# Causal mask of the second score pass: from TensorE's matmuls to selects on GpSimd

## The chip, the cores and the metric

The kernel runs on the 8 cores of one Trainium2 chip, one sequence of the batch per core, with nothing exchanged between cores. The time of a run is that of the slowest core, in microseconds of the device. Before the change it was 536.94 us, the median of three runs (536.41 to 539.37).

## The reference, cut to what matters

One transformer layer over x of shape (8, 1024, 256), 16 heads of 16, then a mixture of 16 experts with 8 chosen, and one shared expert. The part that the change touches is causal attention:

```python
w = jnp.einsum('bhqd,bhkd->bhqk', q, k) / dk
mask = jnp.tril(jnp.ones((S, S), dtype=x.dtype))
w = w * mask - NEG_BIG * (1.0 - mask)
w = jax.nn.softmax(w, axis=-1)
attn = jnp.einsum('bhqk,bhkd->bhqd', w, v)
```

What follows is a projection, a layer norm, a residual sum, the router, and the experts.

## The kernel before, in words

**Halves.** The 16 heads are four groups of four; the 1024 queries are two tiles of 512. A "half" n is a group with a query tile: (0,0), (0,1), (1,0), (2,0), (3,0), (1,1), (2,1), (3,1) for n = 0 to 7, written (group, tile). A half of tile 0 sees 4 key blocks of 128 keys, one of tile 1 sees 8. Over all halves that is 48 key blocks. In the last four of each half (all four for tile 0, keys 4 to 7 for tile 1) the block lies on the diagonal, so that some of its keys come after some of its queries: 32 of the 48.

**Two passes.** The first pass (steps "first") multiplies queries by keys so that VectorE can take each query's maximum (L863). The maxima are transposed ("maxima", L1201), negated and split in two parts on VectorE ("negate", L884 and L886), and GpSimd writes them by four small DMAs as extra rows of the query stack (`place_maxima`, L634). The second pass (steps "second") multiplies the other way round, keys on the partitions and queries along the row, with the maximum subtracted by those extra rows. ScalarE takes the exponential into one of three buffers `pt` (L994, in a row of 512, 384, 256 or 128 queries), and TensorE multiplies by the values ("values", L1192, which waits for the exponentials of its key block). Both passes add the causal mask in PSUM: after the score of each head of a diagonal block, `scores` issues one more 128x128 matmul (L1097) that adds -4e10 above the diagonal. In the trace those of the first pass read `banks<-mask,ident_r`, those of the second `banks<-ident_r,mask`, 128 of each. A unit with 256 queries or fewer holds two heads, a wider one holds one.

**After the values.** ScalarE copies the sums out of PSUM ("collect", L1008), GpSimd fetches their denominators by a DMA ("gather", L625), VectorE inverts them ("inverse", L776), GpSimd splits the inverses in three bfloat16 parts ("parts", L615 and L618), SyncE lays them out by head ("part_rows", L556), TensorE spreads them ("norm", L1115), VectorE multiplies ("scale", L780), ScalarE rounds ("halves", L980) and GpSimd makes the rest ("low", L640). `collect` of half n waits until `low` of half n-2 is done, as `attn_raw` has two buffers.

**The order.** `attention_schedule` writes one list of steps for all engines. Each first or second unit, and a few others, takes one unit of its clock; one first unit goes between second units at a pace that the planner sets. Everything else is due at a distance in units after what it follows: values 3 units after the last second unit of their key block, `inverse` 12 and `norm` 30 units after the last values of a half, and after `norm` of half 4 (the last of tile 0) the steps of the first token tile by the list `WAY`: project, moments, znorm, residual, transpose, round, route, tanh, by_token, choose. Every engine works through its own steps in the order of that list and waits by semaphores. Of 160 first and 160 second units, numbered by that clock, the first second unit is unit 38, the last first unit is unit 302, and the units from there to 348 are second units with the last steps of the first token tile between them. Seven PSUM banks go round among the units; the exponential of key block k waits for the values of key block k-3. The experts follow, in an order of their own.

**GpSimd** fills the stacks by memsets at the start (L605), and then goes through the list for `place_maxima`, `gather`, `parts`, `low`, the roots of the layer norms and the application of the second one (`x1norm`, L306 to L324).

Of the kernel before, what the change touches and what calls it, by code (L numbers as in the profile page):

```python
# [7 lines left out]
ALU = mybir.AluOpType  # L8
# [9 lines left out]
P = 128  # L18
EPS = 1e-5
S, D, H, DH = 1024, 256, 16, 16  # L20
TILE = 512
NT = S // TILE
SUB = TILE // P
# [4 lines left out]
PAIRS = HG // 2  # L28
# [19 lines left out]
PROBS = 3  # L48
# [4 lines left out]
HALVES = [(0, 0), (0, 1)] + [(g, qh) for qh in range(NT) for g in range(1, NG)]  # L53
# [4 lines left out]
def keys(qh):  # L58

    return SUB * (qh + 1)  # L60


def key_count(n, j=0):

    return sum(keys(qh) for _, qh in HALVES[:n]) + j
# [28 lines left out]
           for par in heads_of(width(qh, j))]  # L94


def first_count(n):

    return sum(f[0] <= n for f in FIRSTS)


def second_count(n, j):

    return sum(f[:2] <= (n, j) for f in SECONDS)
# [26 lines left out]
def attention_schedule():  # L131
# [5 lines left out]


    TO_MAXIMA, ROUND_TRIP = 3, 14
    TO_INVERSE, TO_NORM = 12, 30  # L140


    WAY = [("project", 9), ("project", 12), ("project", 15), ("project", 18), ("moments", 20), ("znorm", 26),
# [28 lines left out]
    def at(distance, kind, *args):  # L172
        due.append((time + distance, len(steps), len(due), kind, args))
# [28 lines left out]
    def second():  # L202
        n, j, pr, par = seconds.pop(0)
        unit("second", n, j, pr, par)
        if (pr, par[-1]) == (PAIRS - 1, 1):
            at(3, "values", n, j)

    credit = 0
    for done, f in enumerate(FIRSTS):
        n = f[0]  # L210
# [117 lines left out]
def build(nc, x_in, w1_in, b1c_in, b1v_in, w2_in, gate_in, ebias_in, w_in, ident_in, masks_in,  # L328
# [4 lines left out]
    with ExitStack() as es:  # L333
# [3 lines left out]
        def sem(name):  # L337
            return es.enter_context(nc.semaphore(name))
# [111 lines left out]
        s_f, s_mx, s_merged = sem("first_scores"), sem("first_max"), sem("max_merged")  # L450
        s_mT, s_mh, s_ml, s_row = sem("maxT"), sem("neg_max_hi"), sem("neg_max_lo"), sem("max_rows")
        s_s, s_exp, s_pv, s_on = sem("second_scores"), sem("exped"), sem("values"), sem("attn_raw_done")
        s_sum, s_inv, s_part, s_invh = sem("sums"), sem("inverted"), sem("inverse_parts"), sem("inverse_by_head")
        s_rest = sem("inverse_rest")
        s_sp, s_an, s_ah, s_al = sem("spread"), sem("attn_normed"), sem("attn_hi"), sem("attn_lo")
# [38 lines left out]
        with nc.Block() as block:  # L494
# [94 lines left out]
            def _(pool):  # L589
# [53 lines left out]
                def split(w):  # L643
# [4 lines left out]
                    for a in range(3):  # L648
# [4 lines left out]
                        pool.tensor_tensor(wl[:, r, a], es_[w % STAGES][:, a], wh[:, r, a].bitcast(F32), ALU.subtract  # L653
                                           ).then_inc(s_el, 1)

                for step in ATTENTION + EXPERTS:
                    if step.kind == "low":
                        low(step.args[0])
                    if step.kind == "gather":
                        gather_sums(step.args[0])  # L660
                    if step.kind == "negate":
                        place_maxima(step.args[0])
                    if step.kind == "parts":
                        split_inverse(step.args[0])
                    if step.kind == "root":
                        n_z.root(pool, step.args[0])
                    if step.kind == "x1norm":
                        t, = step.args
                        n_x1.root(pool, t)
                        n_x1.apply_beside(pool, t, lambda s: x[:, t, s], lambda s: xn[:, s])  # L670
                    if step.kind == "down":
                        n = step.args[0]
                        w, t = ORDER[n]
                        if n == last_use[w] and w + WBUF < NW:
                            split(w + WBUF)
                        if w == NW - 1:
                            n_y.root(pool, t)
# [349 lines left out]
            def _(pe):  # L1027
# [121 lines left out]
                for step in ATTENTION:  # L1149
                    banks_free(step.free)  # L1150
                    token_step(step)
                    if step.kind == "qk":
                        qk_product(step.args[0], ps[:, step.bank])
                    if step.kind == "v":
                        v_product(step.args[0], ps[:, step.bank])
                    if step.kind == "first":
                        n, pr, i, part, pars = step.args
                        g, qh = HALVES[n]
                        if g and qh == 0:
                            pe.wait_ge(s_ld[g - 1], LOADS)  # L1160
                        w = seen(n, i, part)
                        wide = max(w, LEAST)
                        a = g * PAIRS + pr
                        block_i = slice((i - qh * SUB) * P, (i - qh * SUB + 1) * P)
                        scores(step, pars, lambda par: qs[:, qh, a, block_i],
                               lambda par: ks[:, 2 * a + par, part * TILE:part * TILE + wide], wide,
                               w - P if part == qh else None, (identr, mask)).then_inc(s_f, 1)
                    if step.kind == "second":
                        n, j, pr, pars = step.args
                        g, qh = HALVES[n]  # L1170
                        w = width(qh, j)
                        if (pr, pars[0], j) == (0, 0, 0):
                            pe.wait_ge(s_row, 64 * (n + 1))
                        wide = max(w, LEAST)
                        a = g * PAIRS + pr
                        scores(step, pars, lambda par: ks[:, 2 * a + par, j * P:(j + 1) * P],
                               lambda par: qs[:, qh, a, TILE - wide:], wide, wide - w if j >= qh * SUB else None,
                               (mask, identr)
                               ).then_inc(s_s, 1)
                    if step.kind == "values":  # L1180
                        n, j = step.args
                        g, qh = HALVES[n]
                        w = width(qh, j)
                        key = key_count(n, j)
                        if g == 0:
                            pe.wait_ge(s_vc, j // 2 + 1)
                        pe.wait_ge(s_exp, second_count(n, j))
                        if j == 0:
                            after(pe, s_on, n)
                        for hd in range(HG):  # L1190
                            col = (g * HG + hd) * VW
                            last = pe.matmul(po[hd * SLOT:(hd + 1) * SLOT, TILE - w:TILE], vs[:, j, col:col + SLOT],  # L1192
                                             pt[:, key % PROBS, hd, 0:w], start=j == 0, stop=j == keys(qh) - 1)
                        last.then_inc(s_pv, 1)
                    if step.kind == "maxima":
                        n, = step.args
                        if HALVES[n][1]:
                            pe.wait_ge(s_merged, sum(qh for _, qh in HALVES[:n + 1]))
                        else:
                            pe.wait_ge(s_mx, first_count(n))  # L1200
                        pe.transpose(ps[0:2 * PAIRS * SUB, step.bank, 0:P], mx[:, n % 2, 0], ident[:]).then_inc(s_mT, 1)  # L1201
                    if step.kind == "norm":
                        spread_inverses(step.args[0], ps[:, step.bank])
# [95 lines left out]
```

## Time and profile before

The profiled execution took 536.24 us, with a span of 534.4 us on its slowest core, core 0 (530.6 to 534.4 us over the cores).

| engine | busy us | share of the span |
|---|---|---|
| TensorE, matmul (PE) | 500.0 | 94% |
| TensorE, weight load (PEld) | 393.4 | 74% |
| VectorE (DVE) | 354.6 | 66% |
| ScalarE (ACT) | 201.3 | 38% |
| GpSimd (POOL) | 192.1 | 36% |

The span is to be read as three parts: loading, projections and the first scores to 58 us; the stretch in which second units run, from 58 to 224 us, with the first units of later halves between them to some 195 us; and the experts from 224 us to the end. Busy time of matmuls is modelled from pipelined instructions, so gaps between weight loads and the chain of waits say more than the busy share. In the chain of the whole span PE holds 76%, POOL 9%, DVE 7%, DMA 3% and ACT 2%.

### The profile page before, as it was taken

The page shows a single profiled execution, that of the slowest core. Times are in us where ns is not written, and L with a number is a line of the kernel's source. Part 1 is how long each engine was busy: PE and PEld are TensorE (multiplying, and loading weights), DVE is VectorE, ACT ScalarE, POOL GpSimd, SP SyncE. Part 2 cuts the span into 40 slices and gives each one's busy share as a digit, 9 for nine tenths or more (in the row PEclk, how much of TensorE's full clock was granted, in tenths as well). Part 3 has the DMA queues.
Part 4 walks back from the last instruction along what each step waited for, and adds up shares of the span by engine and source line. Part 5 has one row for each costly group of instructions (what it writes and reads, how often), then busy time and mean ns, then how long its engine had stood idle before and what let it go on. Part 6 is the DMA issues. An engine that isn't in the chain of part 4 may idle for free.

```text
span 534.4 us, 7866 instructions; the slowest of 8 cores (530.6 to 534.4 us)
## 1 busy us (share of the span) xinstructions
PE 500.0 (94%) x2960; PEld 393.4 (74%) x2960; DVE 354.6 (66%) x715; ACT 201.3 (38%) x366; POOL 192.1 (36%) x231
## 2 busy tenths in 40 slices
PE   6799878999899899999999999999999999999991
PEld 3479565676657554688788888888888888888881
DVE  2569883469984984175759666665766667566666
ACT  3441236564363668532322323232232323323233
POOL 2699112232322253112207955324552255400002
PEclk9999798999999999999999999999999999999997
DMA  7149792002000011200000230111101110000002
GB/s 182 45 100 256 130 169 64 3 4 62 3 3 3 1 63 33 88 2 0 2 1 15 105 118 2 60 59 60 53 8 60 59 60 1 0 2 0 1 1 79
DMA packets 14733, 26.15 MB, mean 49 GB/s; under 512 B 6204, under 2 KB 8904, under 8 KB 14696
## 3 DMA queue, kind: packets, MB, share of 16 engines
q1 hardware_dynamic: 13272, 25.43, 17.8%
q0 software_dynamic: 1280, 0.21, 0.5%
q8 instruction: 24, 0.39, 0.3%
q14 instruction: 13, 0.11, 0.1%
q10 hardware_dynamic: 144, 0.00, 0.0%
HBM read 21.14 MB, written 4.19 MB: 47 GB/s over the span
## 4 chain that ended last, share of the span: by engine, by line
PE 76%; POOL 9%; DVE 7%; DMA 3%; ACT 2%; issue 2%; ACTq 0%; SPq 0%; POOLq 0%
PE banks L274 54%; PE banks L1095 13%; PE banks L1192 6%; POOL k_stack L605 4%; DMA q_stack<-neg_max 2%; POOL q_stack L605 2%; PE banks L1097 2%; DVE max L863 1%; POOL q_stack L634 1%; DMA x<-in_x 1%; ACT probs L994 1%; ACT normed L317 1%; DVE probs L809 1%; DVE norm_x_stats L754 1%; DVE norm_y_stats L295 0%
## 5 line engine op out<-in xcount | busy, mean ns | idle before, releaser
L274 PE MATMUL banks<-xT_hi,k_stack 128*128 128x512 f32 x544 | 176.7, 396 | 1.1 <-issue 0.8
L274 PEld LDWEIGHTS banks<-xT_hi,k_stack 128*128 128x128 f32 x544 | 102.3, 188 | 24.9 <-issue 1.7
L863 DVE TENSOR_REDUCE max<-banks 128x1 f32<-128x512 f32 (+3 forms) x160 | 94.0, 627 | 35.6 <-PE banks L1097 24.3
L994 ACT ACTIVATE probs<-banks 128x512 f32<-128x512 f32 (+2 forms) x160 | 82.4, 559 | 82.0 <-PE banks L1097 63.5
L274 PE MATMUL banks<-xT_lo,k_stack 128*128 128x512 f32 x272 | 107.5, 395 | 0.0
L274 PEld LDWEIGHTS banks<-k_stack 128*128 128x128 f32 x816 | 101.9, 190 | 4.3 <-DVE k_stack L793 0.9
L274 PE MATMUL banks<-k_stack 128*128 128x256 f32 x816 | 103.2, 282 | 0.8 <-DVE k_stack L793 0.7
L1016 ACT ACTIVATE probs<-banks 128x512 f32<-128x512 f32 x68 | 40.6, 598 | 162.4 <-PE banks L274 162.3
L787 DVE SCALAR_TENSOR_TENSOR probs<-probs,banks 128x512 f32<-128x512 f32 x68 | 46.7, 686 | 81.7 <-ACT probs L1016 81.6
L649 POOL TENSOR_TENSOR k_stack<-w_stage,one 128x512 fp32r<-128x512 f32 x39 | 45.1, 1155 | 113.7 <-PE banks L274 113.7
L1095 PE MATMUL banks<-q_stack,k_stack 128*128 128x512 f32 (+2 forms) x192 | 69.7, 408 | 7.4 <-DMA q_stack<-neg_max 6.0
L1095 PE MATMUL banks<-k_stack,q_stack 128*128 128x512 f32 (+2 forms) x192 | 68.1, 401 | 1.9 <-DVE k_stack L713 0.9
L1095 PEld LDWEIGHTS banks<-q_stack,k_stack 128*128 128x128 f32 x192 | 36.0, 193 | 32.3 <-DVE max L863 11.4
L274 PEld LDWEIGHTS banks<-xT_lo,k_stack 128*128 128x128 f32 x272 | 51.2, 188 | 10.8
L1020 ACT ACTIVATE k_stack<-probs 128x512 fp32r<-128x512 f32 x68 | 42.7, 628 | 35.7 <-DVE probs L789 35.6
L809 DVE SCALAR_TENSOR_TENSOR probs<-banks,combine,probs 128x256 f32<-128x256 f32 x128 | 53.0, 476 | 2.4 <-PE banks L274 2.4
L653 POOL TENSOR_TENSOR k_stack<-w_stage,k_stack 128x512 fp32r<-128x512 f32 x39 | 50.8, 1303 | 3.0
L793 DVE TENSOR_TENSOR k_stack<-probs,k_stack 128x512 fp32r<-128x512 f32 x68 | 49.0, 722 | 3.0
L789 DVE SCALAR_TENSOR_TENSOR probs<-probs,banks 128x512 f32<-128x512 f32 x68 | 46.7, 687 | 2.4
L1095 PEld LDWEIGHTS banks<-k_stack,q_stack 128*128 128x128 f32 x192 | 36.7, 196 | 15.5 <-DVE max L863 5.4
L1192 PE MATMUL banks<-probs,v 128*32 128x512 f32 (+3 forms) x384 | 41.0, 501 | 2.7 <-ACT probs L994 2.1
L634 POOL DMA_DIRECT2D q_stack<-neg_max x32 | 16.6, 524 | 54.5 <-DVE neg_max L886 54.1
(120 smaller groups left out, 466.3 us busy)
## 6 DMA issues: line engine op xcount, KB each, us to landing
w_stage<-in_w SPq DMA_DIRECT2D x18, 768.0 KB, 4.8
q_stack<-qk_scratch SPq DMA_DIRECT2D x36, 64.0 KB, 2.9
k_stack<-qk_scratch SPq DMA_DIRECT2D x18, 128.0 KB, 4.8
qk_scratch<-qk_hi SPq DMA_DIRECT2D x4, 256.0 KB, 6.4
qk_scratch<-qk_lo SPq DMA_DIRECT2D x4, 256.0 KB, 6.3
out<-x SPq DMA_DIRECT2D x4, 256.0 KB, 2.2
x<-in_x SPq DMA_DIRECT2D x2, 256.0 KB, 4.1
x<-in_x SPq DMA_DIRECT2D x1, 512.0 KB, 9.7
```

What stands on the lines that cost most here:

```text
L274: last = pe.matmul(out, a(c), b(c), start=(c == 0 and n == 0), stop=(c == chunks - 1 and n == 2))
L649: pool.tensor_tensor(wh[:, r, a].rearrange("p c n -> p (c n)"), es_[w % STAGES][:, a].rearrange("p c n -> p (c n)"), one[:].broadcast_to(( ...
L653: pool.tensor_tensor(wl[:, r, a], es_[w % STAGES][:, a], wh[:, r, a].bitcast(F32), ALU.subtract).then_inc(s_el, 1)
L787: dve.scalar_tensor_tensor(v[:, k], th[:, k], 1.0, ps_g[:, k], ALU.add, ALU.mult).then_inc(s_g, 1)
L789: dve.scalar_tensor_tensor(h[:, r, k], v[:, k], 0.5, ps_u[:, k], ALU.mult, ALU.mult).then_inc(s_h, 1)
L793: dve.tensor_tensor(hl[:, r, k], h[:, r, k], hh[:, r, k].bitcast(F32), ALU.subtract).then_inc(s_hl, 1)
L809: dve.scalar_tensor_tensor(y[:, t, s], ps_y(t)[:, s], combine[:, t, s, w - 1:w], y[:, t, s], ALU.mult, ALU.add).then_inc(s_acc, 1)
L863: dve.tensor_reduce(m[:, par[0]:par[-1] + 1, pr, i % SUB], heads(step, par, 0, seen(n, i, part)), AX.X, ALU.max).then_inc(s_mx, 1)
L994: act.activation(pt[:, key % PROBS, 2 * pr + par[0]:2 * pr + par[-1] + 1, 0:w], heads(step, par, wide - w, wide), ACT.Exp, scale=float(DH) ...
L1020: act.activation(hh[:, n % 2, k], h[:, n % 2, k], ACT.Copy).then_inc(s_hh, 1)
L1095: last = pe.matmul(o, lhs(par), rhs(par), start=True, stop=mask_at is None)
L1192: last = pe.matmul(po[hd * SLOT:(hd + 1) * SLOT, TILE - w:TILE], vs[:, j, col:col + SLOT], pt[:, key % PROBS, hd, 0:w], start=j == 0, stop ...
```

## The change

In the second pass the mask matmuls are left out (`scores` gets no mask), so that the exponentials of later keys hold some positive number. GpSimd then sets those to zero: after the exponential of each pair of heads in a diagonal block it runs one `affine_select` over 128 partitions by two heads by 128 queries, in place in `pt`. Values of a diagonal block wait for these selects too, and are due 5 units after their last second unit in place of 3. `norm` is due 40 units after the last values of a half in place of 30. The first pass keeps its masks.

```diff
+def masked(n, j):
+    return j >= HALVES[n][1] * SUB
...
-    TO_INVERSE, TO_NORM = 12, 30
+    TO_INVERSE, TO_NORM = 12, 40
...
-            at(3, "values", n, j)
+            at(3 + 2 * masked(n, j), "values", n, j)
...
+                exped = 0
+                no_weight = pool.to_reg(0.0)
                 for step in ATTENTION + EXPERTS:
+                    if step.kind == "second":
+                        n, j, pr, par = step.args
+                        exped += 1
+                        if masked(n, j) and par[-1] == 1:
+                            own = pt[:, key_count(n, j) % PROBS, 2 * pr:2 * pr + 2, 0:P]
+                            pool.wait_ge(s_exp, exped)
+                            pool.affine_select(own, own, pattern=[[0, 2], [1, P]], base=0, channel_multiplier=-1,
+                                               compare_op=ALU.is_ge, fill=no_weight).then_inc(s_causal, 1)
...
-                               lambda par: qs[:, qh, a, TILE - wide:], wide, wide - w if j >= qh * SUB else None,
-                               (mask, identr)
-                               ).then_inc(s_s, 1)
+                               lambda par: qs[:, qh, a, TILE - wide:], wide, None, None).then_inc(s_s, 1)
...
                         pe.wait_ge(s_exp, second_count(n, j))
+                        if masked(n, j):
+                            pe.wait_ge(s_causal, masked_count(n, j))
```

## Rows read from the trace of the kernel before

**Rows 1.** Busy time by stretch: window, length, PE, PEld, DVE, ACT, POOL, clock, DMA.

```profile
58.00:81.10 23.10, 19.27 (x118) 15.63 (x118) 17.61 (x35) 7.38 (x14) 2.00 (x4) 0.87 0.95 161
81.10:116.00 34.90, 34.26 (x237) 22.41 (x238) 16.17 (x31) 21.22 (x42) 8.88 (x21) 0.95 0.08 21
116.00:197.00 81.00, 76.21 (x506) 50.54 (x505) 66.62 (x136) 43.59 (x84) 25.24 (x52) 1.00 0.09 22
197.00:224.00 27.00, 25.60 (x189) 13.65 (x188) 10.62 (x34) 21.07 (x45) 6.64 (x12) 1.00 0.19 61
```

**Rows 2.** Chain of waits in order of time (start, us, what), at 71 us.

```profile
71.30 1.50 POOL q_stack L634 x3
72.80 8.20 DMA q_stack<-neg_max
```

**Rows 3.** Chain of waits, shares by line, 81.1 to 116 us.

```profile
by line: PE banks L1095 49.6%; PE banks L1192 28.2%; PE banks L1097 8.9%; ACT probs L994 8.2%; issue 2.7%; ACT attn_raw L1008 1.4%; PE banks L1115 0.9%; PE banks L1201 0.6%
```

**Rows 4.** Line 1097 from 81.1 to 116 us: duration ns min/median/max, first and last start.

```profile
L1097 PE MATMUL banks<-ident_r,mask x32: 220/222/227, 93.9 to 115.9; 128*128 128x128 f32 x32
L1097 PE MATMUL banks<-mask,ident_r x28: 220/222/309, 83.1 to 112.4; 128*128 128x128 f32 x28
```

**Rows 5.** Chain of waits, shares by line, 116 to 197 us.

```profile
by line: PE banks L1095 38.3%; PE banks L1192 15.8%; PE banks L274 9.4%; DVE max L863 8.8%; issue 5.4%; PE banks L1097 5.0%; POOL q_stack L634 2.5%; DVE norm_x_stats L754 1.7%; POOL xT_lo L640 1.6%; DVE x L751 1.6%; DVE attn_raw L780 1.6%; 
```

**Rows 6.** Line 1097 from 116 to 197 us.

```profile
L1097 PE MATMUL banks<-ident_r,mask x49: 218/222/227, 115.9 to 178.3; 128*128 128x128 f32 x49
L1097 PE MATMUL banks<-mask,ident_r x48: 220/222/227, 117.9 to 192.6; 128*128 128x128 f32 x48
```

**Rows 7.** Chain of waits, shares by line, 197 to 224 us.

```profile
by line: PE banks L1095 41.4%; PE banks L1192 37.8%; PE banks L1097 7.2%; issue 5.3%; ACT probs L994 3.9%; ACT attn_raw L1008 2.2%; PE banks L274 1.7%; PE banks L1115 1.2%; PE banks L1141 0.7%; ACTq L265 0.1%
```

**Rows 8.** Line 1097 from 197 to 224 us.

```profile
L1097 PE MATMUL banks<-ident_r,mask x32: 220/222/227, 197.4 to 221.6; 128*128 128x128 f32 x32
```

**Rows 9.** Line 324 of GpSimd in the whole span.

```profile
L324 POOL TENSOR_SCALAR normed<-x,norm_x_rstd,norm_x_shift x8: 552/556/992, 188.6 to 256.3; 128x256 f32<-128x256 f32 x8
```

**Rows 10.** Timeline of GpSimd (start, us, line, operation): small and large operations.

```profile
135.07 1.27 POOL L640 TENSOR_TENSOR qk_lo<-attn_raw,qk_hi 128x512 fp32r<-128x512 f32 x1 [2.76 <-ACT qk_hi L980]
...
211.65 0.67 POOL L618 TENSOR_TENSOR inverse<-inverse,inverse_parts 128x16 f32<-128x16 f32 x1
...
226.33 0.20 POOL L615 CAST inverse_parts<-inverse 128x16 bf16<-128x16 f32 x1 [0.45 <-DVE inverse L776]
226.61 0.22 POOL L618 TENSOR_TENSOR inverse<-inverse,inverse_parts 128x16 f32<-128x16 f32 x1
...
227.46 0.20 POOL L615 CAST inverse_parts<-inverse 128x16 bf16<-128x16 f32 x1
```

**Rows 11.** Timeline of VectorE, at 211 us.

```profile
211.55 0.69 DVE L770 TENSOR_TENSOR k_stack<-w_stage,k_stack 128x512 fp32r<-128x512 f32 x1
```

**Rows 12.** Timeline at the end of the attention, ScalarE and TensorE.

```profile
216.82 1.75 ACT L994 ACTIVATE probs<-banks 128x512 f32<-128x512 f32 x4 [0.41 <-PE banks L1097]
221.76 0.97 PE L1192 MATMUL banks<-probs,v 128*32 128x256 f32 x16
223.88 0.47 PE L274 MATMUL banks<-xT_hi,k_stack 128*128 128x512 f32 x1 [0.83 <-issue]
```

**Rows 13.** Chain of waits in order of time, at 161 us.

```profile
160.92 2.02 POOL q_stack L634 x4
162.94 0.01 issue
162.95 1.32 POOL xT_lo L640
```

**Rows 14.** Timeline of TensorE at 187 us, and of its weight loads at 164 us.

```profile
164.49 0.19 PEld L274 LDWEIGHTS banks<-w_hi,qk_hi 128*128 128x128 f32 x1 [0.70 <-ACT probs L994]
187.54 0.50 PE L1095 MATMUL banks<-q_stack,k_stack 128*128 128x512 f32 x1 [0.79 <-DVE max L863]
```

**Rows 15.** Timeline of ScalarE at 192 us.

```profile
192.45 1.08 ACT L972 ACTIVATE xT_hi<-banks 128x512 fp32r<-128x512 f32 x2
```

**Rows 16.** Timeline of GpSimd at 149 us.

```profile
149.14 0.75 POOL L625 DMA_DIRECT2D sums<-attn_raw  x1 [0.91 <-ACT attn_raw L1008]
```

More of the change, by code:

```diff
@@ L94, with masked_count @@
            for par in heads_of(width(qh, j))]
+def masked(n, j):
+    return j >= HALVES[n][1] * SUB
+def masked_count(n, j):
+    return sum(PAIRS for m, (_, qh) in enumerate(HALVES) for k in range(keys(qh)) if masked(m, k) and (m, k) <= (n, j))
 def first_count(n):
@@ L452, in build @@
         s_s, s_exp, s_pv, s_on = sem("second_scores"), sem("exped"), sem("values"), sem("attn_raw_done")
+        s_causal = sem("later_keys_cleared")
         s_sum, s_inv, s_part, s_invh = sem("sums"), sem("inverted"), sem("inverse_parts"), sem("inverse_by_head")
```

## The prediction

> **What bounds the kernel now.** I read the chain of waits first, by stretch, then the busy time of the same stretches, then timelines where an engine waits. Second units run from 58 to 224 us, and only that third of the span can change: the experts begin at 223.88 us [rows 12] on TensorE, and move as a whole by what the attention ends earlier or later.
>
> From 81.1 to 116 us the chain is TensorE's for close on nine tenths, and the same holds from 197 us on [rows 3, 7]. From 116 to 197 us the chain alternates: TensorE still leads, but VectorE's maxima (8.8%) and some GpSimd and VectorE steps come between [rows 5], and VectorE is busy for 66.6 of 81.0 us [rows 1]. Before 81.1 us the last thing waited for is no engine: GpSimd issues the rows of half 1's maxima from 71.30 us, and their DMA is on the chain for 8.20 us after that [rows 2], while the DMA engines are at 0.95 of their time [rows 1]. So a matmul saved is worth its full time at both ends, about its share of the chain in the middle, and little before 81 us.
>
> **What the masks cost.** From 197 to 224 us there are mask matmuls of the second pass alone, 32 [rows 8], and line 1097 has 7.2% of a chain of 27.0 us [rows 7]: 1.94 us, or 0.061 us for one, though each is listed with 0.22 (they overlap). All 128 would be 7.8 us. By stretch:
> - 81.1 to 116 us: 8.9% of 34.9 us is 3.11 us of line 1097 on the chain [rows 3], of which 32 of 60 are of the second pass [rows 4]: 1.66 us.
> - 116 to 197 us: 5.0% of 81.0 us is 4.05 us [rows 5], 49 of 97 [rows 6]: 2.05 us. This counts only masks that were on the chain, so what VectorE takes over is in it.
> - 197 to 224 us: 1.94 us.
> - Before 81.1 us: by the planner's list 7 masked heads come ahead of the maxima of half 1 (units 38 to 58), 0.4 us. Whether the rows' DMA lands earlier if issued earlier no row shows; from 0 to 0.4, I take 0.2.
>
> Sum: 5.85 us.
>
> **Order.** Two stalls should ease. `place_maxima` of half 6 occupied GpSimd for 2.02 us just ahead of `low` of half 4 [rows 13], and the first projection waited 0.70 us behind it [rows 14]. With `norm` 12 units later (10, and 2 from the values), the rows are long out by then. And while VectorE did the residual of the first token tile, TensorE waited for a maximum, 0.79 us at its worst [rows 14]; 12 units later fewer first units follow. Everything moved runs into other neighbours, so the sum of both, 1.5, is a bound either way; I take 0.7 of gain.
>
> In the other direction the transposes and the rounding of that tile (1.08 us of ScalarE [rows 15]) go from units 298 and 299 to 310 and 311, past the last first unit (302), where TensorE and ScalarE are both nearly full: 25.60 and 21.07 of 27.0 us [rows 1]. TensorE's part only changes place. ScalarE's costs from 0 to 1.1; I take 0.5, as ScalarE has 6 us idle there.
>
> Values 5 units late also hold a buffer longer: after key blocks of two units each, the first exponential of half 7 (unit 321) waits for values of half 6's key 5, now in the list behind unit 321 rather than behind unit 319. Between nothing and one set of values, 0.8 us; I take 0.4.
>
> **The select.** The trace has no select. A GpSimd operation on 128x16 takes 0.20 us [rows 10], one with two inputs on 128x512 takes 1.27 [rows 10]; both bound the price. Nearest is the scale and shift with one input, 128x256, the select's own size: 0.556 us [rows 9]. I take 0.56. Then 64 of them are 36 us on an engine that is busy for 43 us of these 166 (sum of the column in rows 1). In most of the stretch they lie beside other work: in halves 2 to 4 eight selects (4.5 us) meet some 24 units of half a microsecond, and the 2 more units cover exponential to values. Ahead of `place_maxima` stand only selects whose exponentials are done by then.
>
> Of price the Trainium skill has one (GPSIMD Engine Reference, Performance pitfalls for Q7 kernels): a body that compares and selects takes 2.03 cycles an element, at 1.2 GHz and 256 elements an estimate of 0.43 us without dispatch. No row here shows it; by it the end below costs 0.65 in place of 1.5 us and the forecast is 532.0.
>
> **The end** is where nothing hides it. After the exponentials of half 7's key 4 (end at 216.82 + 1.75 = 218.57 us) it took 4.16 us to the end of the last values (221.76 + 0.97) [rows 12]. Now `parts` of half 6 falls in the list right behind key 4's last select, so GpSimd has to do that select, `parts` (226.33 to 227.66 in the quiet case, 1.33 us [rows 10]) and six selects of keys 5 to 7, before the last values (some 0.4): 0.05 + 7 x 0.56 + 1.33 + 0.4 = 5.7 us, 1.5 later than before. At 0.20 us a select it would be hidden (0); at 1.27 it is 10.7, so 6.5 later.
>
> **Sum.** 5.85 + 0.7 - 0.5 - 0.4 - 1.5 = 4.15 us. The profiled execution took 536.24 us (span 534.4 and 1.8 around it); 532.1 on its scale. The median of the runs lies 0.7 above it, so 532.8.
>
> **Rivals.**
> - *GpSimd's queue becomes the bound.* Place: the last four key blocks of halves 6 and 7, where selects come as fast as ScalarE delivers. At 1.27 us each the end costs 6.5, and half 6 some 1.0 (10.2 us of selects against the 9 to 12 of its last units): 5.85 + 0.7 - 0.9 - 6.5 - 1.0 is a loss of 1.9, 538.8 us. The gain is gone from about 1.15 us a select, and from 1.4 the kernel is slower by more than 0.5%. For it: the same scale and shift took 0.992 us at its longest [rows 9]. Against: one input, 256 elements. Even a cheap select could grow: a 0.22 us subtraction took 0.67 [rows 10] while VectorE subtracted two SBUF tiles [rows 11].
>  The Trainium skill states this as a rule (GPSIMD Engine Reference, Key points): GpSimd shares its SBUF interfaces with VectorE and contends with its instructions on two SBUF inputs. The trace agrees, with those two durations.
>  But VectorE's splits of weights should be over 2 us before half 7's key 4, as they were.
> - *TensorE was not what mattered in the middle.* If VectorE's maxima and the late `norm` chain eat all of the 2.05, and the order gives nothing, 1.66 + 1.94 - 0.5 - 0.4 - 1.5 is 1.2: 535.7. For it: VectorE's 82% from 116 to 197 us. `collect` of half 3 must wait for `low` of half 1: this ended at 136.34 [rows 10] and its collect only precedes the gather at 149.14 [rows 16]; 12 of the 18 units between take 9 of these 13 us, so some 3 us are left. Against it: the share of the chain already excludes what wasn't TensorE's.
> - *More than the chain shows.* Both stalls go (1.5), and the selects, the buffer and the rounding are hidden: 5.85 + 1.5, 529.6 us.
>
> **How the numbers follow.** Forecast 0.46 (531 to 535), the middle 0.27, GpSimd's queue 0.15, more than the chain 0.12. The range is 529.0 to 538.8: it takes in the middle case and the end at 1.27 us a select, and leaves out dearer selects and a gain beyond all terms. A measurement of this kernel tells some 0.5% (2.7 us) from no change. Faster by more, under 534.3: nine tenths of the forecast, all of the last case, a little of the middle, 0.55. Slower by more, over 539.6: most of the queue's case, 0.12. The rest, 0.33.
>
> **What would show it.** Right: line 1097 with 128 instructions in place of 256; selects near 0.56 us, back to back after the exponentials of half 7; the interval from half 7's first key to its fourth shorter or equal and the last values waiting for GpSimd, at about 1.5 us; the projection no longer behind `place_maxima`. Wrong: selects above 1.1 us, TensorE waiting for GpSimd in halves 2 to 5, the rows of half 1 landing at another time by more than 1 us, or ScalarE waiting for values for more than 1 us at unit 321.

## The result, and the profile after

The change made the kernel slower: 543.08 us (542.69 to 543.45, four runs) against 536.78 us for the kernel before beside it, a ratio of 1.0096 [1.0075, 1.0117]. The forecast was 532.8 us with a range to 538.8; sign and range both missed. In some executions the cores of a die ran at a lower clock and took some per cent longer; ratios leave these out, times in us are medians of all, so the two can differ by some tenths of a microsecond.

In this part and below, line numbers are those of the changed kernel: the second pass's scores are L1116, its values L1213, the select L676, `place_maxima` L645, `low` L651, `parts` L626 and L629, `collect` L1029, `scale` L801, `norm` L1136, and `znorm`, ScalarE's first layer norm of a token tile, L327. In kernels where SyncE writes the rows, values are L1224, the select L687, `low` L662, `norm` L1147, the rows' issues L521 and `part_rows` L587.

The page of the changed kernel (slowest core, core 1): span, busy time by engine, the chain's shares, and the select's group (busy us, mean ns, idle before it and what ended that).

```profile
span 541.3 us, 7695 instructions; the slowest of 8 cores (534.9 to 541.3 us)
...
PE 497.0 (92%) x2832; PEld 383.5 (71%) x2832; DVE 354.0 (65%) x715; ACT 200.2 (37%) x366; POOL 216.3 (40%) x295
...
PE 70%; DVE 13%; ACT 5%; POOL 4%; issue 3%; DMA 3%; SPq 0%; ACTq 0%; POOLq 0%; DVEq 0%
...
L676 POOL TENSOR_SCALAR_AFFINE_SELECT probs<-probs 128x256 f32<-128x256 f32 x64 | 26.5, 424 | 63.8 <-ACT probs L1015 63.3
```

The change does what it says: 128 matmuls fewer (2,960 before), 64 selects more. The select is cheap, and GpSimd is far from full: it is busy for two fifths of the span. The select's own rows (ns min/median/max, first and last start):

```profile
L676 POOL TENSOR_SCALAR_AFFINE_SELECT probs<-probs x64: 397/407/697, 61.8 to 228.1; 128x256 f32<-128x256 f32 x64
```

TensorE now waits for it. Waits of TensorE in the changed kernel (us in total, times, longest); the kernel before has no row like the first, and 0.6 us in the second:

```profile
PE banks L1213 <- POOL probs L676: 7.3, 6, 2.4
...
PE banks L1213 <- ACT attn_raw L1029: 2.0, 1, 2.0
```

**Where the time went.** ScalarE's `collect` ends each half, so its eight starts cut the attention into pieces that can be laid beside each other. Medians over the eight cores, us, read from ScalarE's timeline: the first collect, the gaps to the next seven, and from the last to the end of the span. (Values two units later move the collects of these kernels too, so a microsecond can pass from one half to its neighbour. The row of e7 is from its slowest execution, 551.9 us against 546.0 to 546.6 of the other three.)

| kernel | first | 1 | 2 | 3 | 4 | 5 | 6 | 7 | last to end | span |
|---|---|---|---|---|---|---|---|---|---|---|
| before | 81.4 | 24.1 | 11.1 | 12.3 | 17.6 | 33.4 | 26.1 | 15.1 | 311.6 | 533.4 |
| changed | 80.3 | 22.5 | 12.9 | 12.0 | 19.2 | 33.2 | 30.0 | 15.5 | 312.3 | 538.7 |
| e1_norm30 | 81.3 | 22.1 | 11.9 | 14.0 | 19.1 | 33.8 | 28.3 | 14.0 | 312.3 | 537.5 |
| e2_rows_sync | 79.7 | 21.8 | 11.0 | 11.7 | 15.3 | 33.1 | 30.0 | 15.5 | 313.1 | 530.4 |
| e3_no_select | 82.3 | 21.7 | 10.0 | 11.5 | 15.3 | 31.6 | 30.0 | 14.6 | 311.6 | 528.1 |
| e4_before_norm40 | 80.9 | 24.6 | 11.1 | 11.5 | 16.2 | 34.4 | 29.0 | 15.1 | 311.6 | 534.5 |
| e5_rows_norm30 | 80.4 | 21.7 | 10.0 | 18.0 | 20.7 | 33.9 | 28.3 | 14.0 | 312.3 | 539.8 |
| e6_before_rows | 81.3 | 24.3 | 11.1 | 12.3 | 17.6 | 33.0 | 26.1 | 15.1 | 311.7 | 532.6 |
| e7_masks_back | 83.5 | 23.2 | 13.7 | 12.4 | 19.2 | 33.6 | 30.5 | 14.8 | 311.7 | 543.7 |
| e8_norm_by_half | 80.4 | 21.8 | 11.0 | 11.7 | 15.3 | 34.0 | 27.6 | 14.0 | 311.7 | 527.5 |
| e9_values3 | 82.6 | 23.2 | 14.1 | 12.1 | 16.9 | 36.4 | 29.3 | 15.4 | 311.7 | 542.6 |
| e10_masks_on | 81.0 | 24.3 | 11.1 | 11.5 | 16.2 | 35.4 | 28.5 | 15.1 | 311.6 | 535.5 |
| e11_no_select | 81.5 | 21.7 | 10.0 | 11.5 | 15.3 | 34.0 | 26.7 | 13.2 | 311.7 | 525.6 |
| e12_rows_gpsimd | 81.6 | 22.5 | 12.9 | 12.0 | 19.1 | 34.0 | 27.6 | 14.0 | 311.7 | 536.1 |

From before to changed, half 1 gains 1.6 us, as masks are gone; halves 2 and 4 lose 1.8 and 1.6; half 6 loses 3.9; the tail 0.7. These are the three places to read.

**Half 4 (and 2): selects behind a step that waits.** GpSimd's timeline in the changed kernel, core 1 (start, us, line, operation, idle before):

```profile
136.55 0.20 POOL L626 CAST inverse_parts<-inverse 128x16 bf16<-128x16 f32 x1
137.63 2.04 POOL L645 DMA_DIRECT2D q_stack<-neg_max  x4 [0.89 <-DVE neg_max L907]
139.68 1.27 POOL L651 TENSOR_TENSOR qk_lo<-attn_raw,qk_hi 128x512 fp32r<-128x512 f32 x1
140.90 0.77 POOL L676 TENSOR_SCALAR_AFFINE_SELECT probs<-probs 128x256 f32<-128x256 f32 x2
```

GpSimd stands still for 0.89 us until VectorE has negated the maxima, is held by `place_maxima` for 2.04 us (the four DMA issues of [rows 13]) and by `low` for 1.27, and only then does two selects. ScalarE had done its last exponential by 139.1 us (its busy share in the windows below). TensorE's timeline shows who pays, in halves 1, 2 and 4 of the same core:

```profile
101.44 0.64 PE L1213 MATMUL banks<-probs,v 128*32 128x256 f32 x8 [0.56 <-POOL probs L676]
...
116.08 0.43 PE L1213 MATMUL banks<-probs,v 128*32 128x128 f32 x8 [1.76 <-POOL probs L676]
...
141.46 1.51 PE L1213 MATMUL banks<-probs,v 128*32 128x384 f32 x8 [2.38 <-POOL probs L676]
```

These three are 4.7 of the 7.3 us in the first row of waits. Another 2.1 are in half 0 (at 72.87 us), where two selects stand behind the four issues for half 1; the rest is 0.2 and 0.3.

And TensorE pays again afterwards. One-microsecond windows of the changed kernel, core 1 (columns as in [rows 1]: PE, PEld, DVE, ACT, POOL, granted clock, DMA):

```profile
139.00:140.00 1.00, 0.08 (x1) 0.00 (x0) 1.00 (x3) 0.12 (x1) 0.99 (x3) 1.00 0.13 12
140.00:141.00 1.00, 0.00 (x0) 0.00 (x0) 0.98 (x2) 0.00 (x0) 1.00 (x2) 0.90 0.03 4
141.00:142.00 1.00, 0.54 (x4) 0.23 (x8) 0.00 (x0) 0.00 (x0) 0.67 (x2) 0.50 0.00 0
...
146.00:147.00 1.00, 1.00 (x7) 0.37 (x9) 0.82 (x2) 0.00 (x0) 0.29 (x1) 0.50 0.00 0
147.00:148.00 1.00, 1.00 (x11) 0.38 (x4) 0.47 (x1) 0.00 (x0) 0.00 (x0) 0.69 0.00 0
148.00:149.00 1.00, 1.00 (x7) 0.71 (x5) 0.61 (x2) 0.53 (x2) 0.39 (x1) 1.00 0.00 0
```

TensorE is still from 139.1 to 141.46 us; the granted clock falls to 0.50 (1.2 of 2.4 GHz) late in it and is 1.00 again only after 147 us. The Trainium skill (TensorE: Matmul & The Clock Gate, Part 1) says that a gate sets the array's rate by how busy it has lately been; the fall behind a standstill here agrees. In the kernel before the clock is 1.00 on all eight cores from 86 to 230 us.

**Half 6: the first token tile's steps, then `scale` behind `choose`.** With `norm` later, the `root` and `znorm` of the first token tile fall into half 6. ScalarE works in the order of the list: it waits for GpSimd's `root` and then does the four operations of `znorm`, ahead of the next exponentials. ScalarE's timeline in the changed kernel, core 1:

```profile
187.59 1.93 ACT L327 ACTIVATE normed<-banks,norm_z_shift,norm_z_rstd 128x256 f32<-128x256 f32 x4 [2.31 <-POOL norm_z_shift L322]
```

TensorE's wait for the exponentials behind it, the longest in this half (same core):

```profile
PE banks L1116 <- ACT probs L1015: 2.3, 1, 2.3
```

In the kernel before this wait is 0.7 us, at the end of half 5. It is 2.2 to 2.4 us in every kernel with the `norm` of half 4 at 40 units (the changed one, e2, e3, e4, e7) and 0.6 to 0.8 in e1, e5, e6, e8 and e12, which have it at 30 (1.8 in e11). Two more waits of TensorE in half 6 are for steps of the same tile, 1.4 us for VectorE's L781 and 0.7 for ScalarE's L996; the kernel before has neither there.

At the end of the half, the `scale` of half 5 stands on VectorE behind the steps of that tile's choice. So it did before; but with both some twelve units later in the list, `halves` of half 5 comes 2 units ahead of half 6's `collect` in place of 12. The chain of waits of the changed kernel, core 1 (start, us, what):

```profile
211.14 0.23 DVE combine L858
211.37 0.02 issue
211.40 0.70 DVE attn_raw L801
...
212.18 0.04 ACT qk_hi L1001
...
212.71 1.07 ACT probs L1015 x2
213.78 0.49 ACT attn_raw L1029
214.27 0.14 issue
214.41 1.06 PE banks L1213 x8
```

One queue hands its delay to the next: VectorE's choice, then `scale`, then ScalarE's rounding (`halves`, L1001), which stands ahead of exponentials and of half 6's `collect`, for which half 7's first values wait: the 2.0 us of the second row of waits (0.6 in the kernel before), 1.2 of them ahead of the `collect` and so in half 6.

**The end.** The chain in the last microseconds of the attention, same core:

```profile
223.45 0.40 POOL probs L676
...
224.64 0.41 POOL probs L676
225.04 0.16 POOL inverse_parts L626
...
226.12 0.21 POOL inverse_parts L626
...
226.34 0.55 SPq L567
...
227.52 1.90 DMA inverse_by_head<-inverse_parts
229.43 0.14 issue
229.56 0.38 PE banks L1136
```

`parts` stands between two selects, as foreseen, but what arrives last is its own transfer to `norm`, not the selects: TensorE's timeline has the last values before that.

```profile
227.17 1.92 PE L1213 MATMUL banks<-probs,v 128*32 128x384 f32 x24
229.56 0.37 PE L1136 MATMUL banks<-inverse_by_head,spread 12*128 12x512 bf16 x1 [0.47 <-DMA inverse_by_head<-inverse_parts]
```

### The profile page after: what moved, and what is told of

It reads as the page before. It is cut to its first block, busy times and chain, and to the rows that moved or that the text cites. A ratio compares the mean times of both kernels' runs of the same rounds, so it can differ in the third digit from the quotient of the medians.

```text
span 541.3 us, 7695 instructions; the slowest of 8 cores (534.9 to 541.3 us)
## 1 busy us (share of the span) xinstructions
PE 497.0 (92%) x2832; PEld 383.5 (71%) x2832; DVE 354.0 (65%) x715; ACT 200.2 (37%) x366; POOL 216.3 (40%) x295
## 4 chain that ended last, share of the span: by engine, by line
PE 70%; DVE 13%; ACT 5%; POOL 4%; issue 3%; DMA 3%; SPq 0%; ACTq 0%; POOLq 0%; DVEq 0%
PE banks L284 55%; PE banks L1116 8%; DVE max L884 5%; PE banks L1213 5%; DMA q_stack<-neg_max 2%; ACT probs L1015 2%; POOL q_stack L645 2%; ACT normed L327 1%; PE banks L1092 1%; DMA x<-in_x 1%; PE banks L1118 1%; PE banks L1052 1%; DVE probs L830 1%; POOL probs L676 1%; DVE norm_x_stats L305 1%
## 5 line engine op out<-in xcount | busy, mean ns | idle before, releaser
L1015 ACT ACTIVATE probs<-banks 128x512 f32<-128x512 f32 (+2 forms) x160 | 81.3, 560 | 86.1 <-PE banks L1116 84.8
L1116 PE MATMUL banks<-k_stack,q_stack 128*128 128x512 f32 (+2 forms) x192 | 67.3, 397 | 3.5 <-ACT probs L1015 2.3
L1116 PE MATMUL banks<-q_stack,k_stack 128*128 128x512 f32 (+2 forms) x192 | 64.5, 401 | 3.8 <-DMA q_stack<-neg_max 2.2
L1116 PEld LDWEIGHTS banks<-q_stack,k_stack 128*128 128x128 f32 x192 | 34.0, 200 | 31.4 <-DVE max L884 13.5
L1213 PE MATMUL banks<-probs,v 128*32 128x512 f32 (+3 forms) x384 | 44.2, 534 | 12.1 <-POOL probs L676 7.3
L676 POOL TENSOR_SCALAR_AFFINE_SELECT probs<-probs 128x256 f32<-128x256 f32 x64 | 26.5, 424 | 63.8 <-ACT probs L1015 63.3
L1116 PEld LDWEIGHTS banks<-k_stack,q_stack 128*128 128x128 f32 x192 | 38.5, 203 | 17.2 <-ACT probs L1015 5.5
```

Source lines behind the costliest of these rows:

```text
L1015: act.activation(pt[:, key % PROBS, 2 * pr + par[0]:2 * pr + par[-1] + 1, 0:w], heads(step, par, wide - w, wide), ACT.Exp, scale=float(DH) ...
L1116: last = pe.matmul(o, lhs(par), rhs(par), start=True, stop=mask_at is None)
```

## Experiments

Each ratio is against the kernel before on the same chip, with its 95% interval; 0.001 is 0.54 us. The first four ran on one chip, the next four on a second, the last four on a third, so differences between kernels of different sets are differences of ratios.

**e1_norm30: undo the late normalisation in the changed kernel.**

```diff
-    TO_INVERSE, TO_NORM = 12, 40
+    TO_INVERSE, TO_NORM = 12, 30
```

> The change with norm back at 30 units; selects and later values stay. Theory A (GpSimd's queue: selects stand behind the maxima's row DMAs and behind low, TensorE stands still at the values, and its clock falls after that) leaves halves 2 and 4 as slow as in the change and gives back nothing there: 542 to 543 us. Theory B (the late norm: the first token tile's steps land among the last second units, where ScalarE waits for VectorE's choose and scale) takes half 6 from 30.0 us back to some 26.5: 539 to 540 us.

Measured: 541.7 us, 1.0064 [1.0041, 1.0088], 1.7 us less than the changed kernel, with intervals that overlap. Half 6 comes back by 1.7 us of its 3.9 and half 7 by 1.5, but half 3 goes from 12.0 to 14.0: there TensorE now waits 1.24 us (core 1, at 127.52 us) for selects that stand behind `low` and `parts` on GpSimd. The late normalisation is part of the loss, and half 3 needs it.

**e2_rows_sync: the changed kernel with the rows of the maxima written by SyncE from half 2 on.** Nothing but the issuing engine changes.

```diff
+FROM_SYNC = 2
...
+                    if step.kind == "negate" and step.args[0] >= FROM_SYNC:
+                        place_maxima(sp, step.args[0])
...
-                    if step.kind == "negate":
-                        place_maxima(step.args[0])
+                    if step.kind == "negate" and step.args[0] < FROM_SYNC:
+                        place_maxima(pool, step.args[0])
```

> The change, with the four row DMAs of the maxima issued by SyncE in place of GpSimd from half 2 on, so that no select stands behind their 2.0 us and behind their wait for VectorE. Theory A: halves 2 and 4 lose the 1.8 and 1.5 to 2.8 us that they gained and the clock stays up between 100 and 150 us: 538.5 to 540 us. Theory B: 542.5 to 543.5 us, as half 6 is untouched.

Measured: 535.87 us, 0.9976 [0.9963, 0.9989]. The difference to the changed kernel, 0.0120, is 6.4 us; halves 2 and 4 fall to 11.0 and 15.3 us, and half 1 by 0.7. The same place on GpSimd's timeline, core 1:

```profile
134.68 1.27 POOL L662 TENSOR_TENSOR qk_lo<-attn_raw,qk_hi 128x512 fp32r<-128x512 f32 x1 [0.30 <-ACT qk_hi L1012]
135.91 0.41 POOL L687 TENSOR_SCALAR_AFFINE_SELECT probs<-probs 128x256 f32<-128x256 f32 x1
```

and the waits and the stretch 136 to 148 us of this kernel's core 1, which in the changed kernel held 9.48 us of matmuls at a mean clock of 0.72:

```profile
PE banks L1224 <- POOL probs L687: 2.6, 3, 2.1
```

```profile
136.00:148.00 12.00, 11.95 (x81) 7.13 (x83) 11.13 (x22) 7.78 (x15) 4.11 (x8) 1.00 0.05 5
```

So in halves 2 and 4 it is the place in the queue that cost, not the selects' work: all 64 are still there, at a median of 0.406 us. The longest wait left, 2.1 us, is the one in half 0, behind the issues for half 1, which stay on GpSimd; no run moves these too.

**e3_no_select: the changed kernel without selects and without the waits for them.**

```diff
-                        if masked(n, j) and par[-1] == 1:
-                            own = pt[:, key_count(n, j) % PROBS, 2 * pr:2 * pr + 2, 0:P]
-                            pool.wait_ge(s_exp, exped)
-                            pool.affine_select(own, own, pattern=[[0, 2], [1, P]], base=0, channel_multiplier=-1,
-                                               compare_op=ALU.is_ge, fill=no_weight).then_inc(s_causal, 1)
...
-                        if masked(n, j):
-                            pe.wait_ge(s_causal, masked_count(n, j))
```

> The change without the selects and without the waits for them (the weights of later keys in diagonal blocks stay in the sums); masks gone, values 5 units late, norm at 40. Theory A: halves 2 to 5 come out at or below those of the kernel before, half 6 stays at some 30 us, and the time is 537 to 539 us. Theory B: what is lost is lost by the order, 541 to 543 us.

Measured: 532.34 us, 0.9898 [0.9876, 0.9921]. Selects and their waits cost 0.0198, 10.6 us, in the changed kernel: half 2 2.9, half 4 3.9, half 5 1.6, the rest from the others (the time to the first collect, 2.0 us longer here, goes the other way). Half 6 stays at 30.0 us, so its loss has another cause; TensorE's wait behind `znorm` is there, at 2.3 us.

**e4_before_norm40: the late normalisation alone, in the kernel before.**

```diff
-    TO_INVERSE, TO_NORM = 12, 30
+    TO_INVERSE, TO_NORM = 12, 40
```

> The kernel before with norm at 40 units and nothing else. Theory A: within 1 us of before, 536 to 538 us. Theory B: half 6 goes from 26.1 to some 30 us and the time to 540 to 541 us.

Measured: 540.14 us, 1.0045 [1.0028, 1.0062]: 2.4 us lost. Half 6 goes from 26.1 to 29.0 and half 5 to 34.4; half 4 gains 1.4 (16.2). The waits of the changed kernel's half 6 are here without any select, the one behind `znorm` in full and the one at `collect` by half (waits of TensorE, core 0; 0.7 and 0.6 in the kernel before):

```profile
PE banks L1095 <- ACT probs L994: 2.2, 1, 2.2
...
PE banks L1192 <- ACT attn_raw L1008: 1.0, 1, 1.0
```

With e3 this gives an account by steps: late normalisation +2.4 us (1 to 1.0045); masks out and values two units later -7.9 (1.0045 to 0.9898); selects and their waits +10.6 (0.9898 to 1.0096). Sum +5.1. Each step starts where the last one ends, so the sum must come out; in another order the terms differ (taking the late normalisation out of the changed kernel gains 1.7 us, e1, not 2.4).

**e5_rows_norm30: both repairs together, e2 with the normalisation 30 units behind.** On e2:

```diff
-    TO_INVERSE, TO_NORM = 12, 40
+    TO_INVERSE, TO_NORM = 12, 30
```

> The row DMAs by SyncE from half 2 on, and norm back at 30. If the queue's loss (some 7 us) and the late norm's (some 3 us in halves 5 and 6) are two things that add up, 533 to 534.5 us. Rival: the late norm also kept parts and low off the selects in halves 2 to 4, so norm at 30 gives back there what half 6 gains: 535.5 to 536.5 us.

Measured: 544.11 us, 1.0105 [1.0082, 1.0129]. The sum of two repairs is slower than either; all expectations missed. Halves 3 and 4 went to 18.0 and 20.7 us. The waits (slowest core) name it:

```profile
PE banks L1147 <- DMA inverse_by_head<-inverse_parts: 7.2, 3, 3.3
```

On that core `parts` is done by 112.9 us, but its transfers (`part_rows`) stand on SyncE behind the four issues of the rows:

```profile
113.59 2.67 SPq L521 DMA_DIRECT2D q_stack<-neg_max  x4
116.38 1.83 SPq L587 DMA_DIRECT2D inverse_by_head<-inverse_parts  x3
```

They land late for 30 units, and TensorE stands still at `norm` until 120.13 us. In e1, with the rows on GpSimd, no `norm` of these halves waits so. The repair put the issues in front of other work in another queue; e2's 40 units cover it. The 40 of the change did something, in the halves where I had given it nothing to do.

**e6_before_rows: the kernel before, rows by SyncE.** On the kernel before:

```diff
+FROM_SYNC = 2
...
+                    if step.kind == "negate" and step.args[0] >= FROM_SYNC:
+                        place_maxima(sp, step.args[0])
...
```

> The kernel before (masks on TensorE, no selects, values 3 units later, norm at 30) with the row DMAs by SyncE from half 2 on. Theory A: there were no selects behind them, so this is the time of before within 1.5 us, 535.5 to 537.5. Rival: the rows on GpSimd held the kernel before up as well (low of half 4 stood behind them for 0.7 us and more): 533 to 535 us, and the mask removal has no part in what the second run of the first call gained on before.

Measured: 536.76 us against 538.44 beside it, 0.996 [0.9945, 0.9976]: 2.1 us gained. Half 5 has 0.4 of it (33.4 to 33.0); where the rest comes from I did not find. Halves 2 and 4 gain nothing here (11.1 and 17.6, as before), so the 1.9 and 3.9 us that e2 gains in them need the selects; at most some 2 of its 6.4 us belong to SyncE's issuing as such.

**e7_masks_back: the changed kernel with the mask matmuls put back, selects kept.**

```diff
-                               lambda par: qs[:, qh, a, TILE - wide:], wide, None, None).then_inc(s_s, 1)
+                               lambda par: qs[:, qh, a, TILE - wide:], wide, wide - w if j >= qh * SUB else None,
+                               (mask, identr)).then_inc(s_s, 1)
```

> The change with the second pass's mask matmuls put back, selects and waits kept (values 5 units late, norm at 40): 128 matmuls of 0.06 us more on TensorE. If TensorE's time matters as it did before, 5 to 8 us more: 548 to 551 us. Theory A: TensorE stands still for GpSimd anyway and the masks fill part of it, 543 to 546 us. Rival C (the fall of the clock is from the missing matmuls themselves): the clock stays at full speed and the time falls below the change's, 540 to 542 us.

Measured: 546.56 us, 1.0175 [1.0127, 1.0223]: the masks cost 0.0079, 4.2 us (by the two intervals, from 1.5 to 7), while TensorE waits for selects anyway. That masks would pay for themselves by keeping TensorE's clock up is ruled out.

**e8_norm_by_half: e2 with the normalisation 40 units behind in halves 0 to 3, 30 in the others,** and the inverse of half 6 due four units earlier, so that `parts` is not between the last selects.

```diff
-    TO_INVERSE, TO_NORM = 12, 40
+    TO_INVERSE, TO_NORM = 12, 30
...
-                at(TO_INVERSE, "inverse", n)
-                at(TO_NORM, "norm", n)
+                at(TO_INVERSE - 4 * (n == NH - 2), "inverse", n)
+                at(TO_NORM + 10 * (n < FIRST_TILE), "norm", n)
```

> The row DMAs by SyncE from half 2 on; norm 40 units late for halves 0 to 3 and 30 for the others; inverse of half 6 due 8 units in place of 12 after its values, so that parts of half 6 comes before the last selects. Theory: half 4 keeps its 15.3 us, halves 5 and 6 come back to some 32.5 and 27 us, and the end (from the last collect to the end of the span) is 1 to 2 us shorter: 531 to 533 us. Rival: the end is set by the six last selects and not by parts, and half 6 by them too: 533.5 to 535 us.

Measured: 532.16 us (530.89 to 533.53), 0.9893 [0.9876, 0.9911]: 1.1% faster than the kernel before, the fastest here that leaves nothing out. Halves 1 to 4 are e2's, half 6 falls from 30.0 to 27.6, half 7 to 14.0 on every core, and the tail is back at 311.7. Its chain at the end (core 7) goes through values to `norm`, with no transfer between:

```profile
216.22 0.64 PE banks L1224 x8
216.86 0.08 issue
216.94 0.43 PE banks L1224 x8
217.37 0.32 PE banks L1147
```

**e9_values3: e8 with values three units behind everywhere.**

```diff
-            at(3 + 2 * masked(n, j), "values", n, j)
+            at(3, "values", n, j)
```

> The version of the last run (rows by SyncE, norm by half, inverse of half 6 early) with the values of diagonal blocks due 3 units late again in place of 5. If the 2 more units cover exponential and select, as I forecast, TensorE now stands still at the values of 32 key blocks for a few tenths each: 535 to 538 us. Rival: the wait was hidden by the lag of TensorE itself, and what the two units cost at the ends of halves (collect 2 units late, ScalarE waiting for a buffer) comes back: 531 to 532.5 us.

Measured: 546.51 us, 1.0159 [1.0119, 1.0198]. The two units are worth 0.0266, 14.3 us; without them TensorE (core 1) waits 17 times:

```profile
PE banks L1224 <- POOL probs L687: 15.4, 17, 2.6
```

**e10_masks_on: e8's order with masks on TensorE, values three units behind, no selects.** On e8:

```diff
-            at(3 + 2 * masked(n, j), "values", n, j)
+            at(3, "values", n, j)
...
-                            pool.affine_select(own, own, pattern=[[0, 2], [1, P]], base=0, channel_multiplier=-1,
...
-                               lambda par: qs[:, qh, a, TILE - wide:], wide, None, None).then_inc(s_s, 1)
+                               lambda par: qs[:, qh, a, TILE - wide:], wide, wide - w if j >= qh * SUB else None,
+                               (mask, identr)).then_inc(s_s, 1)
```

> The same version with masks on TensorE, no selects and values 3 units late: the kernel before with the schedule's three repairs alone. If removing the masks is worth what the chain of waits had (5.9 us less what the selects cost, some 4 to 5), 535.5 to 537 us. Rival: the repairs of the order are the whole gain, 532 to 533.5 us.

Measured: 539.72 us, 1.0046 [1.0021, 1.007]. The order by itself gains nothing: half 6 keeps 28.5 and half 5 takes 35.4. In half 5 TensorE waits 1.6 us, on every core, for exponentials that stand behind `znorm` on ScalarE; for half 6 I have no cause. Under this order the exchange of masks for selects, with the values' two units, is worth 1.0046 less 0.9893, 8.2 us.

**e11_no_select: e8 without selects and waits.** On e8:

```diff
-                            pool.affine_select(own, own, pattern=[[0, 2], [1, P]], base=0, channel_multiplier=-1,
...
-                            pe.wait_ge(s_causal, masked_count(n, j))
```

> The same version without selects and waits for them (weights of later keys stay in the sums), values 5 units late. Theory: with GpSimd's queue free of row DMAs the selects are almost hidden, and this is within 2 us of it: 530 to 532 us. Rival: selects still cost TensorE 3 us and more in halves 5 to 7: under 529.5 us.

Measured: 530.24 us, 0.9855 [0.9825, 0.9886]. What selects still cost in e8 is 0.0038, 2.0 us; the two intervals overlap, but halves 2, 6 and 7 (1.0, 0.9 and 0.8 us less) agree on its size.

**e12_rows_gpsimd: e8 with the rows on GpSimd again.** On e8:

```diff
-                    if step.kind == "negate" and step.args[0] < FROM_SYNC:
-                        place_maxima(pool, step.args[0])
+                    if step.kind == "negate":
+                        place_maxima(step.args[0])
```

> The change with norm by half (40 units for halves 0 to 3, 30 for the others) and the inverse of half 6 early, row DMAs again on GpSimd: the fastest version so far without its first repair. If the two losses add up, it takes back the 3.7 us of the order alone: 538.5 to 540.5 us, with halves 2 and 4 as slow as in the change (12.9 and some 19 us) and half 6 at 27.6. Rival: with norm back at 30 the queue's loss grows, as when all norms went back: 541 us and more.

Measured: 540.04 us, 1.0023 [0.9991, 1.0054]. 0.0130, 7.0 us, come back, in halves 2 and 4 (12.9 and 19.1) as in the changed kernel. The two causes are separate: place in the queue some 6 to 7 us, due times 4 to 4.5 (e8 to e2, 0.0083; the inverse of half 6 is in it). They add up: from the changed kernel the rows alone gain 6.4 us (e2), the due times alone 3.9 (1.0096 to 1.0023), both 10.9 (to 0.9893).

## Why the prediction was wrong, step by step

- **Masks: right in kind, too small.** The stretch that the chain gave to TensorE did shrink; half 1 by 1.6 us even in the changed kernel. Without selects, masks out and values later are worth 7.9 us (e4 to e3) or 10.3 (e10 to e11, 0.0191), against 5.85 - 0.4 in the sum. Both of these also hold the values' two units. With TensorE waiting for selects it is some 4.2 (e7). So the masks were worth more than the chain said where nothing else became late, and how much less they are worth where TensorE waits is known only roughly.
- **The price of a select: right side, over a third too high.** 0.407 us against the 0.56 taken from [rows 9]. The estimate of 0.43 from the Trainium skill (GPSIMD Engine Reference, Performance pitfalls for Q7 kernels) agrees better with the trace than the nearest row did.
- **The end: the working held, the price did not.** From 224.64 us, when key 4's last select could start, the last values took until 227.17 + 1.92 = 229.09 (4.5 us). The working with 0.407 in place of 0.56 gives 4.6 where the prediction had 5.7, and the kernel before took 4.16 [rows 12]. So the selects cost the end some 0.3 us and not 1.5. The tail in the table begins only after the last values: its 0.7 us (312.3 against 311.6) go with the inverses' transfer, which was not in the sum; in e8, where `parts` is earlier, the tail is 311.7.
- **The step that failed: "In most of the stretch they lie beside other work".** It compared amounts: 4.5 us of selects beside 24 units. The next sentence, "Ahead of `place_maxima` stand only selects whose exponentials are done by then", looked at the queue in one direction only: what a select delays. It didn't ask what delays a select. `place_maxima` waits for VectorE and holds GpSimd for 2 us, so each select behind it is as late as VectorE's maxima. All numbers but the length of that wait were in the rows: 2.02 us [rows 13], `low` at 1.27 [rows 10], five units of some half a microsecond from the exponentials to the values. 2.02 + 1.27, the select's own 0.4 and a wait for VectorE on top, against 2.5 us of units, leave a stall of one to two microseconds. The term was 1.5 us, at the end alone; measured 10.6 (e3), of which 6.4 go when the rows leave GpSimd's queue (e2). In the sum's own terms, gains positive: masks less buffer had 5.45, and measured 7.9; the later `norm` had 0.2, and measured -2.4; the selects had -1.5, and measured -10.6.
- **The rival that named the queue named the wrong place and condition.** It wanted dear selects in halves 6 and 7. They were cheap, and halves 2 and 4 stalled. The sign to look for ("TensorE waiting for GpSimd in halves 2 to 5") was the right one.
- **The clock was in no term.** In half 4 the changed kernel loses 3.9 us to e2. TensorE stands still for 2.4 of them on every core; the clock has a part in the rest, as half 4 takes 20.3 and 20.4 us on cores 1 and 3, where the mean clock over the ten microseconds around the end of the standstill is 0.66, and 18.9 to 19.2 on the other six, at 0.83. Half 7 shows it too. In the changed kernel on core 1 and on core 0, from collect to collect, with the same instructions:

```profile
213.70:229.20 15.50, 14.27 (x89) 5.75 (x89) 5.86 (x11) 11.07 (x25) 5.31 (x15) 0.89 0.19 54
```

```profile
207.90:221.90 14.00, 12.82 (x89) 5.39 (x89) 5.86 (x11) 11.04 (x25) 5.32 (x15) 1.00 0.21 60
```

 Here 1.5 us go with a mean clock of 0.89 in place of 1.00; in all five cores are at 0.89 and take 15.5 us, three at 1.00 and take 14.0.
- **The later `norm`: wrong sign.** It had +0.7 for eased stalls and -0.5 for ScalarE's share of the moved token tile. It cost 2.4 us (e4). "ScalarE's costs from 0 to 1.1" counted the moved tile's operations where they land, as work. What they did was to stand in VectorE's and ScalarE's queues ahead of exponentials, `scale`, `halves` and `collect`, with TensorE at the far end (2.3 us behind `znorm`, 2.0 at the `collect`). It is the same oversight as with the selects. Nor did I see what the later `norm` gives in the early halves: at 30, `low` and `parts` stand among the selects of half 3 (e1), and with the rows on SyncE the parts' transfers are late (e5). And the 0.70 us [rows 14], read as the first projection's wait behind `place_maxima`, is a weight load's and put down to ScalarE; the matmul itself waited 0.47 us for `low`.
- **The rivals for the other outcomes** (the middle not TensorE's, or more than the chain) were about the gain. The gain was there, and larger; the loss was elsewhere.

## What to carry to other kernels

Before work moves to an engine that looks idle, read that engine's queue at each place where the work lands: what stands in front, what that waits for, and how many units of cover remain; the busy share says nothing of it. Lay every moved step into the queues of all engines it touches, in both directions, and follow a delay through to the engine that sets the end. A due time that fits one stretch can be wrong in another, and two repairs, one of which helps and the other does no harm alone, can hurt together (e1 and e2 against e5); set them by stretch (e8).

## What the hardware showed unexpectedly

A stall of TensorE of 2.4 us was followed by more than 6 us at half clock, as the one-microsecond windows show; the 1.76 us before 116.08 by half clock from 117 to 120 us on the same core. Standstills of one length had different sequels on the eight cores: after 2.4 us the clock fell on all, for longer on cores 1 and 3; after 1.76 us on six, while cores 4 and 7 stayed at 1.00; after the 2.0 us ahead of half 7's first values on five. And issuing the four small DMAs from SyncE holds its queue for longer, 0.65 us each, yet that engine had nothing behind them that TensorE wanted soon in the halves with the later `norm`. Source rows of e2, core 1:

```profile
L521 SPq DMA_DIRECT2D q_stack<-neg_max x24: 634/654/780, 82.4 to 193.4; - x24
```
